# New order of the pieces in two attentions, and the first one's weight preparation moved inside it

**Trace summary.** The page is one execution under the profiler, slowest core; times in us unless marked ns, Lnnn a source line. Parts: engine busy times, 40 slices in busy tenths (PEclk is TensorE's granted clock), DMA queues, the critical chain, the costliest instruction groups (busy, mean ns, idle before and its releaser), DMA issues.

```text
span 2317.6 us, 34536 instructions
## 1 busy us (share of the span) xinstructions
PE 1963.1 (85%) x13752; PEld 1118.5 (48%) x13752; DVE 1601.6 (69%) x2485; ACT 1054.3 (45%) x1463; POOL 546.4 (24%) x524
## 2 busy tenths in 40 slices
PE   2589999999997499999999948999999278999997
PEld 2355566566664344444444425666666133444443
DVE  5476677667675755544445446878888669999997
ACT  2243433443333443322233324555554468778773
POOL 0122222122220000111000011222222015656665
PEclk9989999999997599999999979999999689999998
DMA  7000000000021100000000030000000100000000
GB/s 293 1 1 1 1 2 1 1 2 1 1 74 76 46 1 0 0 0 0 0 0 0 1 120 10 1 2 1 2 1 1 36 1 1 19 19 19 19 37 37
DMA packets 22278, 47.98 MB, mean 21 GB/s; under 512 B 4464, under 2 KB 4592, under 8 KB 20720
## 3 DMA queue, kind: packets, MB, share of 16 engines
q1 hardware_dynamic: 22144, 46.10, 5.4%
HBM read 37.71 MB, written 8.39 MB: 20 GB/s over the span
## 4 chain that ended last, share of the span: by engine, by line
PE 59%; DVE 26%; ACT 5%; issue 5%; POOL 3%; DMA 0%; ACTq 0%; POOLq 0%; SPq 0%; DVEq 0%
PE psum L1169 10%; PE psum L635 10%; PE psum L1155 10%; PE psum L553 9%; PE psum L603 3%; PE psum L592 3%; DVE work_mem L1731 2%; DVE w_mem L1739 2%; PE psum L576 2%; PE psum L616 2%; DVE work_mem L1722 2%; PE psum L1609 2%; PE psum L1597 2%; POOL work_mem L835 2%; PE psum L564 1%
## 5 line engine op out<-in xcount | busy, mean ns | idle before, releaser
L835 POOL TENSOR_TENSOR work_mem<-work_mem 128x616 f32<-128x616 f32 x128 | 155.8, 1217 | 681.7 <-DVE work_mem L736 681.7
L553 PE MATMUL psum<-work_mem,w_mem 128*128 128x512 f16 x1152 | 278.3, 394 | 25.7 <-DVE work_mem L773 25.7
L1597 PE MATMUL psum<-w_mem 128*128 128x512 f16 x1024 | 250.3, 392 | 39.2 <-DVE work_mem L1731 37.7
L635 PE MATMUL psum<-w_mem,work_mem 128*128 128x512 f16 x1152 | 271.1, 392 | 2.8 <-DVE work_mem L791 2.8
L699 ACT ACTIVATE work_mem<-psum 77x1024 f16<-77x1024 f32 x128 | 130.6, 1020 | 274.2 <-PE psum L603 273.8
L1169 PE MATMUL psum<-w_mem,work_mem 128*128 128x512 f16 x1024 | 232.0, 389 | 17.1 <-DVE work_mem L1230 17.1
L1155 PE MATMUL psum<-work_mem,w_mem 128*128 128x512 f16 x1024 | 241.9, 379 | 0.0
L1846 POOL TENSOR_TENSOR work_mem<-work_mem,ctxT 128x512 f32<-128x512 f32 x120 | 182.3, 1550 | 27.9 <-DVE ctxT L1772 15.0
L553 PEld LDWEIGHTS psum<-work_mem,w_mem 128*128 128x128 f16 x1152 | 114.4, 101 | 153.8 <-DVE work_mem L773 27.2
L1597 PEld LDWEIGHTS psum<-w_mem 128*128 128x128 f16 x1024 | 99.3, 100 | 169.1 <-DVE work_mem L1731 52.2
L635 PEld LDWEIGHTS psum<-w_mem,work_mem 128*128 128x128 f16 x1152 | 114.7, 101 | 135.4 <-issue 15.6
(11 more groups left out here) (247 smaller groups left out, 3490.2 us busy)
## 6 DMA issues: line engine op xcount, KB each, us to landing
x_sb<-in_x SPq DMA_DIRECT2D x8, 1024.0 KB, 14.3
out_x<-x_sb SPq DMA_DIRECT2D x8, 1024.0 KB, 4.3
w_mem<-in_w_fc SPq DMA_DIRECT2D x1, 4096.0 KB, 14.8
work_mem<-in_w_proj SPq DMA_DIRECT2D x1, 4096.0 KB, 12.5
work_mem<-in_w2T SPq DMA_DIRECT2D x4, 1024.0 KB, 10.4
work_mem<-in_L_wkv SPq DMA_DIRECT2D x1, 3072.0 KB, 14.1
w_mem<-in_w1T SPq DMA_DIRECT2D x3, 1024.0 KB, 7.0
work_mem<-in_L_wq SPq DMA_DIRECT2D x1, 2048.0 KB, 7.7
```

Source lines behind the costliest of these rows:

```text
L553: last = pe.matmul(psum[:, bank(p), :], wq[:, wi, k, j * P:(j + 1) * P], xT[:, xi, k, :], start=(n == 0), stop=(n == 3 * KC - 1))
L635: last = pe.matmul(psum[:, bank(p), :], oT[:, t % 2, oi, c, :], wo[:, wi, c, :], start=(n == 0), stop=(n == 3 * OC - 1))
L835: pool.tensor_tensor(e[:, g0 % 2], e[:, g0 % 2], mx[:, g0 % 2].unsqueeze(2).to_broadcast([P, 8, NKEY]), ALU.subtract).then_inc(less, 1)
L1597: last = pe.matmul(psum[:, g % FB, :], w["w1"][:, n % KC, m * P:(m + 1) * P], xT[:, b % 2, n // KC, n % KC, :], start=(n == 0), stop=(n == ...
```

**Timings so far.**

| | before |
|---|---|
| time, median of 3 | 2319.92 us |
| the profiled execution: time | 2319.44 us |
| its span | 2317.6 us |
| its mean granted TensorE clock | 0.938 |
| PE busy | 1963.1 us (85%) |
| DVE (VectorE) busy | 1601.6 us (69%) |
| ACT (ScalarE) busy | 1054.3 us (45%) |
| POOL (GpSimd) busy | 546.4 us (24%) |

**Task.**

```python
# x: (8, 512, 512) f32, ctx_768: (8, 77, 384) f32
x = x + L0_xattn(layernorm(x), ctx)     # 16 heads of 64; layernorm again inside, gamma, beta; mask 512x77
x = x + L0_ffn(layernorm(x))            # 512 -> 2048 -> 512
x = x + L1_xattn(layernorm(x), ctx)     # 16 heads of 32, no mask in effect
x = x + L1_ffn(layernorm(x))            # 512 -> 2048 -> 512, a width-3 convolution between

# L0_xattn:
q = (xn * gamma + beta) @ Wq            # (512, 1024)
k, v = split(context @ Wkv)             # (384, 2048)
attn = softmax(where(mask, q @ k.T * 64 ** -0.5, -inf))
return (attn @ v) @ Wo + bo             # (1024, 512)
```

**Modification.** The first attention's separate preparation is gone. Its loads are issued in a new order (w_q, gamma, beta and the first sequence of x come first, w_o and most of x later), the raw weights lie in the space of x sequences that are not loaded yet, and the maxima, scalings and splits are spread over the lists of the attention itself, above all over its lead-in, in which the first sequence's projections are made. The maximum of w_q goes across partitions by a TensorE transpose, a reduction and a product with ones; that of w_o likewise; those of the context, w_k and w_v by GpSimd in one call. The scale of w_q is bounded by a product of maxima in place of the largest bias. The low parts of w_v and w_o are made on GpSimd, and GpSimd clears the space of the keys. Apart from that, the order of the items between S, T and PV is new in both attentions. `vector_after`, `scalar_after`, `tensor_before` and the like are called at the items that they name.

```diff
+            def sync(sp):
+                start_counters(sp, True)
+                sp.dma_start(raw_q, d["L0_wq"].rearrange("(k p) n -> p k n", p=P)).then_inc(got_q, 16)
+                sp.dma_start(gam, d["gamma"]).then_inc(got_q, 16)
+                sp.dma_start(bet, d["beta"]).then_inc(got_q, 16)
+                load_x(sp, 0, x_first)
+                sp.dma_start(raw_c, d["ctxT"].rearrange("(k p) n -> p k n", p=P)).then_inc(got_c, 16)
+                sp.dma_start(m8, d["mask0"].rearrange("(t p) k -> p t k", p=P)).then_inc(mask_in, 16)
+                load_x(sp, 1, x_second)
+                for raw, got, c in ((raw_k, got_k, 0), (raw_v, got_v, INNER)):
+                    sp.dma_start(raw, d["L0_wkv"][:, c:c + INNER].rearrange("(k p) n -> p k n", p=P)).then_inc(got, 16)
+                sp.dma_start(bo_b, d["bo"].rearrange("(a n) -> a n", a=1).to_broadcast([P, DM])).then_inc(bo_in, 16)
+
...
+            def load_rest(sp):
+                sp.wait_ge(bias_mm, 1)
+                sp.wait_ge(lo, LO_Q)
+                sp.dma_start(raw_o, d["L0_wo"].rearrange("(k p) n -> p k n", p=P)).then_inc(got_o, 16)
+                sp.wait_ge(lo, LO_K)
+                sp.wait_ge(v_lo, 2)
+                for b in (3, 4, 5):
+                    load_x(sp, b, x_in)
+                sp.wait_ge(recs, 3)
+                sp.wait_ge(steps, ALL_STEPS)
+                load_x(sp, 2, x_second)
+                sp.wait_ge(o_lo, OC // 2)
+                for b in (6, 7):
+                    load_x(sp, b, x_in)
+
+            def tensor(pe):
+                def bias(columns):
+                    for j in columns:
+                        for k in range(KC):
+                            last = pe.matmul(psum[:, 0, j:j + 1], raw_q[:, k, j * P:(j + 1) * P], bet[:, k:k + 1],
+                                             start=(k == 0), stop=(k == KC - 1))
+                    return last
+
+                pe.wait_ge(got_q, 48)
+                bias(range(0, 5))
+                pe.wait_ge(id_done, 2)
+                pe.wait_ge(tops, 1)
+                pe.transpose(psum[0:3, 1, 0:P], am[:, 0:3], id32[:]).then_inc(q_turned, 1)
+                pe.wait_ge(steps, DIAG_STEP)
+                pe.matmul(psum[:, 1, P:P + 3], ones[0:3, :], diag3[0:3, :], start=True, stop=True).then_inc(q_spread, 1)
+                bias(range(5, INNER // P)).then_inc(bias_mm, 1)
+
...
+            def maxima_of_q(dve):
+                dve.wait_ge(got_q, 48)
+                step(dve, dve.tensor_reduce(rowmax, raw_q, AX_X, ALU.max, apply_absolute_value=True))
+                dve.tensor_reduce(am[:, 1:2], rowmax, AX_X, ALU.max)
+                dve.tensor_reduce(am[:, 2:3], bet, AX_X, ALU.max, apply_absolute_value=True)
+                step(dve, dve.tensor_tensor(rowmax, rowmax, gam, ALU.mult))
+                dve.tensor_reduce(am[:, 0:1], rowmax, AX_X, ALU.max, apply_absolute_value=True).then_inc(tops, 1)
+
+            def spread_of_q(dve):
+                dve.wait_ge(id_done, 2)
+                dve.wait_ge(q_turned, 1)
+                step(dve, dve.tensor_reduce(col[0:3], psum[0:3, 1, 0:P], AX_X, ALU.max))
+                step(dve, dve.tensor_scalar(diag3[0:3, :], id32[0:3, 0:3], col[0:3, 0:1], None, ALU.mult))
+                assert n_steps[0] == DIAG_STEP
+
+            def reciprocal_of_q(dve):
+                dve.wait_ge(q_spread, 1)
+                step(dve, dve.tensor_copy(top[:, 0:3], psum[:, 1, P:P + 3]))
+                step(dve, dve.scalar_tensor_tensor(out=top[:, 1:2], in0=top[:, 1:2], scalar=0.5, in1=top[:, 2:3],
+                                                   op0=ALU.mult, op1=ALU.mult))
+                step(dve, dve.tensor_tensor(top[:, 0:1], top[:, 0:1], top[:, 1:2], ALU.max))
+                step(dve, dve.tensor_scalar(tops_k[:, 0:1], top[:, 0:1], TINY, None, ALU.max))
+                step(dve, dve.reciprocal(rec[:, 0:1], tops_k[:, 0:1]))
+                dve.tensor_scalar(gs, gam, rec[:, 0:1], None, ALU.mult).then_inc(recs, 1)
+                dve.wait_ge(bias_mm, 1)
+                step(dve, dve.tensor_scalar(qbias, psum[:, 0, 0:INNER // P], rec[:, 0:1], None, ALU.mult))
+
+            def hi_of_q(act):
+                act.wait_ge(recs, 1)
+                for k in range(KC):
+                    act.activation(wq[:, 0, k, :], raw_q[:, k, :], ACT.Copy, scale=gs[:, k:k + 1]).then_inc(hi, 1)
+
+            def lo_of_q(dve):
+                dve.wait_ge(recs, 1)
+                for k in range(KC):
+                    dve.wait_ge(hi, k + 1)
+                    dve.scalar_tensor_tensor(out=wq[:, 1, k, :], in0=raw_q[:, k, :], scalar=gs[:, k:k + 1],
+                                             in1=wq[:, 0, k, :], op0=ALU.mult, op1=ALU.subtract).then_inc(lo, 1)
+
...
+            def scaled_wv(act, i):
+                c = slice(i * INNER // 2, (i + 1) * INNER // 2)
+                act.wait_ge(recs, 2)
+                act.activation(wv[:, 0, :, c], raw_v[:, :, c], ACT.Copy, scale=rec[:, 3:4]).then_inc(v_steps, 1)
+                act.wait_ge(v_steps, i + 1)
+                act.activation(raw_v[:, :, c], raw_v[:, :, c], ACT.Copy, scale=rec[:, 3:4]).then_inc(hi, 1)
+
+            def lo_of_wv(pool):
+                for i in range(2):
+                    c = slice(i * INNER // 2, (i + 1) * INNER // 2)
+                    pool.wait_ge(hi, HI_V + i)
+                    pool.tensor_tensor(wv[:, 1, :, c], raw_v[:, :, c], wv[:, 0, :, c], ALU.subtract).then_inc(v_lo, 1)
+
...
+            def vector_after(p, dve):
+                if p == ("x", 0, 0):
+                    mask_rows(dve)
+                elif p == ("x", 0, NT - 1):
+                    maximum_of(dve, raw_c, got_c, 3)
+                elif p == ("q", 0, 0):
+                    maximum_of(dve, raw_k, got_k, 4)
+                elif p == ("q", 0, 1):
+                    maximum_of(dve, raw_v, got_v, 5).then_inc(tops, 1)
+                elif p == ("q", 0, 2):
+                    reciprocals(dve, 2, 3, 3)
+                    score_scales(dve)
+                elif p == ("q", 0, 3):
+                    lo_of(dve, raw_c, ctxT[:], 3, 2, LO_C)
+                elif p == ("q", 0, 4):
+                    lo_of(dve, raw_k, wk, 4, 2, LO_K)
+                elif p == ("S", 0, 0):
+                    maximum_of(dve, raw_o, got_o, 6).then_inc(tops, 1)
+                elif p == ("S", 0, 3):
+                    reciprocals(dve, 3, 6, 1)
+                    out_scale(dve)
+
...
+            def tensor_before(p, pe):
+                if p == ("q", 0, 0):
+                    pe.wait_ge(lo, LO_Q)
+                elif p == ("k", 0, 0):
+                    pe.wait_ge(lo, LO_K)
+                elif p[0] == "v" and p[1] == 0:
+                    pe.wait_ge(v_lo, p[2] + 1)
+                elif p == ("wo", 0, 0):
+                    pe.wait_ge(o_lo, OC // 2)
+
+            def scalar_before(p, act):
+                if p == ("q", 0, 0):
+                    act.wait_ge(steps, QBIAS_STEP)
+                elif p == ("k", 0, 0):
+                    act.wait_ge(cleared0, 2)
+
+            def vector_start(dve, statistics):
+                maxima_of_q(dve)
+                spread_of_q(dve)
+                statistics(0)
+                reciprocal_of_q(dve)
+                assert n_steps[0] == QBIAS_STEP
+                lo_of_q(dve)
+
+            def gpsimd_start(pool, rstds):
+                rstds(0)
+                clear(pool)
+                all_maxima(pool, 2, 3, 3)
+                lo_of_wv(pool)
+                rstds(1)
+
...
             if L == 0:
-                before_t = {0: ["wo"], 1: ["x2"], 2: ["wo"], 3: ["q1"], 4: ["wo"], 5: ["q3"], 6: ["wo"], 7: ["q6"]}
-                after_t = {0: ["o", "x0"], 1: ["o", "x3"], 2: ["o"], 3: ["o", "q2"], 4: ["o"], 5: ["o", "q4"],
-                           6: ["o", "q5"], 7: ["o", "q7"]}
-                after_pv = {0: ["x1"], 1: ["q0"], 2: ["v0"], 4: ["k0"], 6: ["k1"], 7: ["v1"]}
+                before_t = {1: ["x2"], 2: ["wo", "v0"], 4: ["wo"], 5: ["q1", "q4"], 6: ["q5"], 7: ["k1"]}
+                after_t = {0: ["wo", "x0", "x1"], 1: ["x3"], 5: ["q0"], 7: ["q3"]}
+                after_pv = {0: ["o"], 1: ["o"], 2: ["q2", "o"], 3: ["o"], 4: ["o", "k0"], 5: ["o"], 6: ["o", "wo"],
+                            7: ["q7", "q6", "o", "v1"]}
             else:
-                before_t = {0: ["wo"], 1: ["x2"], 2: ["wo"], 3: ["q0"], 4: ["wo"], 5: ["q1"], 6: ["wo"], 7: ["q3"]}
-                after_t = {0: ["o", "x0"], 2: ["o"], 4: ["o"], 5: ["q2"], 6: ["o"]}
-                after_pv = {0: ["x1"], 1: ["x3"], 2: ["v0"], 3: ["k0"]}
-            STATS = 3 if L == 0 else 5
+                before_t = {0: ["wo", "x0"], 1: ["x1", "x2"], 2: ["wo"], 3: ["q0"], 4: ["k0", "wo"], 5: ["q1"],
+                            6: ["wo"]}
+                after_t = {0: ["o"], 2: ["o"], 4: ["o"], 6: ["o", "q3"]}
+                after_pv = {1: ["v0", "x3"], 5: ["q2"]}
+            STATS = 5 if L == 0 else 4
```

(78 more changed lines are left out.)

196 lines of the change are left out of this document (164 added, 32 removed).

**Outcome.** The edit saved 5.0% of the run time.

The changed kernel took 2204.81 us (median of four runs, 2203.67 to 2205.62), the one before, run beside it, 2319.75 us: a ratio of 0.9504, 95% interval 0.9487 to 0.952.

A forecast was written before the change was run, and what follows sets the result against it. The prediction took TensorE to set the pace in the body (busy 75.63 of 80 us, VectorE 57.20). Gains of 40 + 28 + 5 + 10 = 83 us gave 2237 us, range 2215 to 2268.

The forecast's parts named there:

- The lead-in: Start to first scores: x first turned at about 33 us, 5 us given back, first scores at 74 us, gain about 40.
- The first attention's body: First scores to that attention's end: query product no longer waits for the last turned x; gain 28 us plus 5.
- The price: First attention: the query product's wait and slower matmuls, 3.5 + 2.5 us in each of seven sequences, 42 us removed in full.
- The discount: First attention: 28 us counted of 42, since short items stand close together, where VectorE has more to do than TensorE.
- the 5 put down: First attention's first sequence: 5 us gained, as its own waits go while w_o comes in.
- The second attention: Second attention: first scores waiting for q3 lose 11.0 us, and some clock after; 10 us gain counted of about 25.
- The 25: Second attention: about 25 us, the amount out of which the prediction counted 10 as gain.
- the discount to 10: Second attention: only 10 us of about 25 counted as gain.
- the sentence: Second attention: the prediction's statement that 11.0 us go to first scores waiting for q3, and some clock after.

**Why the prediction named the right places and fell short of the gain.**

**The outcome.** The kernel got 115 us faster for three reasons of 44, 40 and 31 us. The weight preparation of the first attention no longer stands ahead of all work (first scores at 70.66 in place of 114.50 us). In the first attention, the first query product no longer stands one PV behind the last turned tile of x, where TensorE waited for VectorE: with that one product put back there the first attention's body took 40.7 us longer, which is the whole gain of that stretch. In the second attention the new order is worth 20 us and an earlier slot for the layernorm statistics 10 to 11 us: with the old order back the kernel took 2224.7 us, with order and slot back 2235.5, with the slot back alone 2214.6, against 2204.8. The prediction had 83 us; 4 of the 32 missing lie at the start, 7 in the first attention and 21 in the second.

**The lead-in: right.** The prediction put the first turn of x at 33 us and a 5 us longer lead-in (from there to the first scores) behind it, 40 us in all. Measured: 29.78 us, 5.4 us longer, 43.8 in all. With both item orders put back and the rest of the change kept, the kernel took 2273.8 us, 46 less than before, and its first scores came at 70.95 us: the gain of the start is there without the orders, but with the old order 8.4 us of it are lost again, mostly in a wait of 7.7 us for GpSimd's low part of w_o. The chain of waits of the changed kernel runs here over the load of beta (to 9.4 us), 40 bias products (8.7 us), the statistics (2.5 us) and GpSimd's reciprocal deviations (to 28.9 us). The scaling of w_q, which the prediction counted with 4 to 6 us ahead of the first turn, runs beside them (ScalarE, 23.0 to 27.3 us).

**The first attention's body: right cause, term too small.** The prediction priced the wait of the first query product for the last turned tile, and the slower matmuls behind it, at 6 us a sequence or 42 us in all when fully removed. It then took 28, since short items stand bunched in the new order and VectorE would hold TensorE up there, and 5 more for the first sequence. The price was right: a steady sequence got 6.2 us shorter (78.6 to 72.4). The discount failed. TensorE was busy 410.0 of 410 us in the steady part, at a granted clock of 1.00; VectorE's 312.93 us fit in beside it, bunched items or not. In the first 85.3 us of the body TensorE was idle for 8.5 us in place of 13.0, near the 5 put down. With the query product put back behind the tile, a sequence took 78.3 us again, TensorE waited 26.2 us in seven waits, and the product behind a wait took 4.45 us at a granted clock of 0.61, where it takes 2.75 us at 1.00.

The Trainium skill, page "TensorE: Matmul & The Clock Gate", section "Why this matters for your kernels", says that long idle gaps between bursts of matmuls send the clock back to its lower level; these traces agree, with 0.64 right behind a wait of 3.65 us before the change and 0.61 behind one of 3.82 us with the product put back.

**The second attention: the step that failed most.** The prediction took 10 of about 25 us, from the 11.0 us that the first scores waited for the last query's low part. 30.7 us went, and neither the 10 nor the cause was right. The 25 were near the waits of the steady part, which had 25.8 us without TensorE busy in 361.8 us before and have 4.2 in 332.0 for the same work after, and the busy time fell by 8.2 us more, from 336.0 to 327.8, as the granted clock rose from 0.97 to 0.99. Nearly all went; the discount to 10 had no row behind it. Only 8.5 of the 25.8 us were booked on the last query's low part; 5.5, 5.2 and 3.7 stood on x's low part, the scores less their mask and PV's quotient. The last query's place, on which the sentence rested, carries little in the new order: with it moved back there this attention took 3.4 us longer, mostly a wait of 0.71 in a sequence. I read the 11.0 us now as VectorE being late at the end of a sequence for several reasons, booked on the one operation that it delivered last; no run isolates that. The old order costs 0.85 + 1.42 + 0.83 = 3.1 us of such waits in a steady sequence, 19.9 us of the kernel's time in all; which of its other items make that was not tested.

**What the prediction did not see: the statistics' slot.** The diff moves the statistics of the sequence after next from slot 5 to slot 4 of the second attention, and the prediction gave it no term. It is worth 10.8 us with the old order and 9.8 with the new one. In slot 5 their 2.9 us on VectorE come right ahead of the last two slots and the next sequence's first scores. In the old order they did not lengthen the waits much (3.3 in place of 3.1 us) but moved them together, 0.43, 0.61 and 1.43 us within 8 us, and in five of six places the granted clock behind them fell to 0.50, so that the scores took 1.72 us in place of 0.96 and the projection behind them 3.61 in place of 2.75; in the new order they make one wait of 1.19 us.

**What it did not judge: the maximum of w_q over TensorE.** A GpSimd reduction in its place left the time where it was (2206.5 us). It brought the statistics forward by 4.9 us, but GpSimd began the reciprocal deviations that hang on them only 9.61 us behind its reduction, so x was turned 1.7 us later. That the TensorE way saves time overall is not shown; that it leaves GpSimd free for the next link of the chain is. That of w_o was not tried.

**What to carry to other kernels.**

In a list of work that several engines walk through in the same order, let nothing stand closer behind its producer than the slower engine's backlog: look for the wait that returns once per period, find the operation it waits for, count how much stands ahead of that one in the other engine's list, and move one item. Price such a wait with the matmuls behind it, by their own durations, and don't discount the sum for crowding without a row that shows it. A large job on the helper engine, as the statistics are here, has a place of its own in that list, and one slot can be worth as much as the rest of the reordering.

**What the runs showed of the hardware that was not expected.**

- Several short waits close together were followed by a lower clock, as one long wait is. With the old order and the old slot, waits of 0.43, 0.61 and 1.43 us within 8 us stood ahead of a granted clock of 0.50 (the level of 1.2 GHz) over the next 1.8 us. So it was in five of six places, and in all six of the kernel before, where the projection behind took 3.90 to 4.44 us in place of 2.75. In the sixth place waits of 0.92, 0.60 and 1.43 us left the clock at 1.00, so these waits alone don't decide it. Waits of 0.85, 1.42 and 0.83 us, spread over 16 us, and a single one of 1.19 us, left it at 1.00. The Trainium skill, page "TensorE: Matmul & The Clock Gate", has a case of this kind in the section "A second HAM failure mode: psum-queue depth-cycling", where frequent short pauses between groups of matmuls move the clock to and fro.
- A GpSimd reduction across partitions has a row of 0.39 us, and its result was in use 2.6 us behind its start, but GpSimd's next operation began 9.61 us behind its end, though its inputs were there 7.3 us earlier. The Trainium skill, page "GPSIMD Engine Reference", section "2.1 Instruction dispatch", gives the first call of a freshly loaded routine about 6 us that no row of a profile shows; that this is what the gap consists of no run here shows.
